# Attention in rounds of four head pairs: new instruction lists and new PSUM banks

## What was changed

Only `ORDER` and `BANKS` differ. No job is added or taken away except that a `hot` job (four transposes of a constant, 19 of them in all) may stand elsewhere. TensorE's list now has, from pair 4 on, rounds of four pairs: four `transposes`, four `scores` of the next four pairs, two `sum`s (four pairs), then full-array work; from about pair 56 on, and in two rounds before, the pattern is broken. The lists of the other engines follow the same rounds, and nearly every job has another bank. Counted in the two lists of TensorE:

| unbroken runs in TensorE's list | before | after |
|---|---|---|
| of `scores` and `transposes` (64 rows) | 45 | 22 |
| of `sum` (64 columns) | 23 | 17 |
| of full-array work, after one of these | 39 | 22 |

The start also changes: `scores.0` stands behind five `lntA`, five `qkv` sets and four `mean` jobs, where it stood behind three, three and two. A part of the diff:

```diff
 ORDER = {
     "PE": """
-        hot.14 qkv0.2 vwo.2 lntB.0 aout.1 qk.0 qk.1 qk.2 scores.0 scores.1 scores.2 lntF.1 qk.3 v3.0 gF0.1 qk.4 gF1.1 qk.5 qk.6
-        gF2.1 v2.0 mean.2 scores.3 scores.4 scores.5 qk.7 v1.0 v0.0 dnF.1 transposes.0 transposes.1 transposes.2 dbF.1
-        transposes.3 scores.6 scores.7 sum.1 sum.3 lntB.1 lntA.3 aout.2 v3.1 qk.8 qk.9 qk.10 qk.11 qkv1.3 v0.1 transposes.4
-        transposes.5 transposes.6 scores.8 scores.9 transposes.7 sum.5 scores.10 scores.11 sum.7 lntF.2 qk.12 qk.13 gF2.2 v2.1
-        gF1.2 qkv0.3 qkv2.3 qk.14 transposes.8 scores.12 scores.13 transposes.9 gF0.2 otA.0 otB.0 mean.3 dnF.2 qk.15 vwo.3 dbF.2
-        v1.1 transposes.10 transposes.11 scores.14 scores.15 sum.9 sum.11 transposes.12 lntB.2 lntA.4 otr.0 aout.3 qk.16 v2.2
-        qk.17 qk.18 v0.2 transposes.13 scores.16 scores.17 sum.13 lntP.0 lntF.3 v3.2 qk.19 gP2.0 gF1.3 v1.2 transposes.14
...
+        qkv2.4 gF2.1 vwo.2 qkv0.4 qk.0 qk.1 v3.0 qk.2 qk.3 scores.0 scores.1 scores.2 scores.3 lntA.5 aout.2 dnF.1 qk.4 qk.5
+        qk.6 v2.0 dbF.1 qkv1.4 qk.7 v0.0 v1.0 vwo.3 transposes.0 transposes.1 transposes.2 scores.4 transposes.3 scores.5
+        scores.6 scores.7 sum.1 sum.3 lntB.1 mean.4 aout.3 qk.8 v3.1 qk.9 qk.10 lntF.2 qk.11 v0.1 otA.0 transposes.4
+        transposes.5 transposes.6 transposes.7 scores.8 scores.9 scores.10 scores.11 sum.5 sum.7 qk.12 gF2.2 gF0.2 otB.0 gF1.2
+        qk.13 otr.0 qkv2.5 lntF.3 v1.1 v2.1 vwo.4 qk.14 qk.15 transposes.8 transposes.9 transposes.10 transposes.11 scores.12
+        scores.13 scores.14 scores.15 sum.9 sum.11 lntP.0 dnF.2 gF0.3 qkv0.5 dbF.2 aout.4 gF1.3 gP2.0 lntA.6 qkv1.5 gP1.0 otA.1
...
     "DVE": """
...
+        pt1.4 pt1.5 pt1.6 pt1.7 mask.8 sign.4 mask.9 mask.10 lnsF.3 sum.5 sum.7 mask.11 inverse.8 qk.12 gF2.2 inverse.9
+        inverse.10 gF0.2 qk.13 gF1.2 otr.0 lntF.3 inverse.11 lnsP.0 qk.14 qk.15 pt1.8 pt1.9 pt1.10 pt1.11 mask.12 mask.13
...
 BANKS = {
...
-    "s0": "1344300732145476173661347560173561747557610737502316627352025050",
-    "s1": "6075172357500740034223034272004172153604403421761777560271276332",
+    "s0": "3143304257453176241237236437413217512071725716377602532576121547",
+    "s1": "5207175663202503067560451025564526344652346000411347461010042733",
...
-    "t0": "3566670462126601705753105353603241647554456255320434144111417162",
-    "t1": "0741241131354567076111234764335002754376722334563101363440765647",
+    "t0": "4672453226575215607560272177417354754732474710644321276236065754",
+    "t1": "2056670431400467314214536300265420612654562573255607104361256267",
...
-    "sum": "0501060303010601000603060204010706000106010603040406060404030507",
+    "sum": "0103060302040004060201060701020600040304060001060403020604000106",
```

More of the change, by code:

```diff
@@ L51 @@
     "PE": """
-        hot.0 hot.1 hot.2 hot.3 hot.4 hot.5 hot.6 lntA.0 hot.7 hot.8 qkv0.0 qkv1.0 qkv2.0 mean.0 hot.9 hot.10 hot.11 lntA.1
-        vwo.0 aout.0 hot.12 qkv2.1 qkv0.1 qkv1.1 lntF.0 mean.1 hot.13 gF0.0 gF1.0 gF2.0 bo.0 lntA.2 dbF.0 qkv2.2 qkv1.2 vwo.1
-        hot.14 qkv0.2 vwo.2 lntB.0 aout.1 qk.0 qk.1 qk.2 scores.0 scores.1 scores.2 lntF.1 qk.3 v3.0 gF0.1 qk.4 gF1.1 qk.5 qk.6
-        gF2.1 v2.0 mean.2 scores.3 scores.4 scores.5 qk.7 v1.0 v0.0 dnF.1 transposes.0 transposes.1 transposes.2 dbF.1
@@ L60 @@
-        qk.17 qk.18 v0.2 transposes.13 scores.16 scores.17 sum.13 lntP.0 lntF.3 v3.2 qk.19 gP2.0 gF1.3 v1.2 transposes.14
-        transposes.15 scores.18 scores.19 transposes.16 sum.15 gF0.3 qk.20 gF2.3 qkv0.4 qkv1.4 qkv2.4 qk.21 qk.22 scores.20
-        scores.21 transposes.17 dnF.3 gP0.0 otA.1 dbF.3 gP1.0 otB.1 transposes.18 scores.22 transposes.19 mean.4 qk.23 vwo.4
-        lntB.3 otr.1 lntA.5 sum.17 qk.24 scores.23 transposes.20 qk.25 sum.19 transposes.21 scores.24 scores.25 sum.21 aout.4
@@ L64 @@
[L64 to L82, removed]
+        hot.0 hot.1 hot.2 hot.3 hot.4 hot.5 hot.6 lntA.0 hot.7 hot.8 qkv0.0 qkv1.0 qkv2.0 hot.9 mean.0 lntA.1 hot.10 hot.11
@@ new lines @@
+        hot.12 vwo.0 qkv0.1 qkv2.1 qkv1.1 hot.13 aout.0 mean.1 bo.0 vwo.1 lntA.2 hot.14 hot.15 lntF.0 qkv0.2 qkv2.2 qkv1.2 gF1.0
+        gF2.0 lntA.3 gF0.0 aout.1 qkv0.3 mean.2 qkv1.3 dbF.0 hot.16 hot.17 lntA.4 qkv2.3 lntF.1 hot.18 mean.3 gF0.1 gF1.1 lntB.0
+        qkv2.4 gF2.1 vwo.2 qkv0.4 qk.0 qk.1 v3.0 qk.2 qk.3 scores.0 scores.1 scores.2 scores.3 lntA.5 aout.2 dnF.1 qk.4 qk.5
+        qk.6 v2.0 dbF.1 qkv1.4 qk.7 v0.0 v1.0 vwo.3 transposes.0 transposes.1 transposes.2 scores.4 transposes.3 scores.5
@@ new lines @@
+        lntB.2 gF2.3 mean.5 vwo.5 gP0.0 v2.2 v0.2 v3.2 qk.16 qk.17 qk.18 v1.2 qk.19 transposes.12 transposes.13 transposes.14
+        transposes.15 scores.16 scores.17 scores.18 scores.19 sum.13 sum.15 dnF.3 qk.20 dnP.0 dbF.3 qk.21 otB.1 qk.22 qk.23
+        transposes.16 transposes.17 transposes.18 transposes.19 scores.20 scores.21 scores.22 scores.23 sum.17 sum.19 lntB.3
+        otr.1 aout.5 qkv2.6 dbP.0 qk.24 v0.3 qk.25 qk.26 v2.3 lntP.1 qk.27 lntF.4 v1.3 transposes.20 transposes.21 transposes.22
@@ new lines @@
+        transposes.23 scores.24 scores.25 scores.26 scores.27 sum.21 sum.23 lntA.7 gF0.4 gF1.4 otA.2 gF2.4 gP0.1 qk.28 v3.3
+        qk.29 qk.30 qk.31 gP2.1 dnF.4 gP1.1 lntF.5 qkv1.6 dbF.4 otB.2 vwo.6 qkv0.6 transposes.24 transposes.25 transposes.26
+        scores.28 scores.29 transposes.27 scores.30 scores.31 sum.25 sum.27 otr.2 mean.6 lntB.4 gF1.5 dnP.1 gF2.5 gF0.5 v1.4
+        v0.4 qk.32 qk.33 qk.34 v2.4 lntP.2 qk.35 transposes.28 transposes.29 transposes.30 transposes.31 scores.32 scores.33
@@ new lines @@
+        scores.34 scores.35 sum.29 sum.31 gP0.2 qk.36 qk.37 gP2.2 qk.38 qk.39 otA.3 dnF.5 transposes.32 transposes.33
+        transposes.34 transposes.35 scores.36 scores.37 scores.38 scores.39 sum.33 sum.35 dbF.5 qkv0.7 otB.3 qkv2.7 qkv1.7 otr.3
+        gP1.2 v3.4 aout.6 lntB.5 otA.4 mean.7 lntP.3 v2.5 qk.40 qk.41 gP0.3 dbP.1 qk.42 v1.5 lntF.6 dnP.2 qk.43 gF0.6 dbP.2 v0.5
+        gF1.6 transposes.36 transposes.37 transposes.38 transposes.39 scores.40 scores.41 scores.42 scores.43 sum.37 sum.39
@@ new lines @@
+        gP1.3 gF2.6 gP2.3 qk.44 qk.45 qk.46 otB.4 qk.47 dnF.6 otr.4 transposes.40 scores.44 transposes.41 transposes.42 dbF.6
+        v3.5 vwo.7 transposes.43 scores.45 scores.46 scores.47 sum.41 sum.43 lntB.6 aout.7 dnP.3 qk.48 lntP.4 qk.49 v2.6 qk.50
+        qk.51 gP2.4 v1.6 transposes.44 transposes.45 transposes.46 transposes.47 scores.48 scores.49 scores.50 scores.51 sum.45
+        sum.47 lntF.7 gP1.4 gP0.4 otA.5 gF2.7 gF1.7 gF0.7 otB.5 qk.52 qk.53 qk.54 dbP.3 otr.5 v0.6 v3.6 qk.55 transposes.48
@@ new lines @@
+        transposes.49 transposes.50 transposes.51 scores.52 scores.53 scores.54 scores.55 lntP.5 dnF.7 sum.49 dbF.7 sum.51 dnP.4
+        gP0.5 otA.6 lntB.7 gP1.5 gP2.5 dbP.4 v0.7 qk.56 qk.57 qk.58 qk.59 v2.7 transposes.52 transposes.53 transposes.54
+        transposes.55 scores.56 scores.57 sum.53 sum.55 scores.58 scores.59 otB.6 qk.60 otr.6 qk.61 v3.7 scores.60 transposes.56
+        qk.62 scores.61 transposes.57 scores.62 v1.7 lntP.6 qk.63 transposes.58 transposes.59 scores.63 sum.57 sum.59
@@ L83 @@
+        transposes.60 transposes.61 gP0.6 transposes.62 transposes.63 sum.61 sum.63 pre0.0 out0.7 pre1.0 out1.7 gP1.6 gP2.6
+        dnP.5 lntP.7 gP1.7 gP2.7 gP0.7 dbP.5 dnP.6 dbP.6 dbP.7
     """,
     "ACT": """
-        lntA.0 qkv0.0 qkv1.0 w0.0 qkv2.0 dist.0 lntA.1 w5.0 vwo.0 w3.0 w4.0 w2.0 qkv2.1 qkv1.1 qkv0.1 lntF.0 gF0.0 w1.0 gF1.0
-        gF2.0 dist.1 lntA.2 qkv2.2 vwo.1 oh.0 lntB.0 qkv0.2 vwo.2 qkv1.2 exp0.0 lntF.1 exp1.0 exp1.1 gF0.1 exp0.1 gF1.1 exp0.2
-        exp1.2 gF2.1 v3.0 v2.0 hhF0.1 hhF1.1 hhF2.1 exp0.3 exp1.3 exp1.4 v1.0 v0.0 dnF.1 pt0.0 pt0.1 pt0.2 dist.2 exp0.4 pt0.3
@@ L88 @@
[L88 to L107, removed]
@@ L108 @@
-        exp1.58 sum.55 v0.7 exp0.57 exp0.58 v1.7 exp0.59 exp1.59 exp1.60 pt0.56 gP2.5 exp0.60 exp0.61 exp1.61 ot.6 pt0.57 pt0.58
-        exp0.62 exp1.62 pt0.59 exp1.63 exp0.63 hhP0.5 sum.57 v3.7 pt0.60 pt0.61 pt0.62 hhP2.5 pt0.63 sum.59 sum.61 gP1.5 sum.63
-        lntP.6 hhP1.5 gP1.6 dnP.5 gP2.6 gP0.6 lntP.7 hhP1.6 hhP2.6 gP0.7 hhP0.6 gP2.7 gP1.7 dnP.6
+        lntA.0 qkv0.0 qkv1.0 qkv2.0 w1.0 lntA.1 dist.0 w2.0 qkv0.1 vwo.0 qkv1.1 qkv2.1 dist.1 lntA.2 vwo.1 w0.0 lntF.0 w4.0 w5.0
+        qkv2.2 gF1.0 gF2.0 qkv0.2 gF0.0 lntA.3 qkv1.2 qkv0.3 dist.2 qkv1.3 lntA.4 lntF.1 qkv2.3 w3.0 gF0.1 gF1.1 lntB.0 dist.3
@@ new lines @@
+        gF2.1 vwo.2 qkv0.4 oh.0 qkv2.4 hhF1.1 hhF2.1 hhF0.1 v3.0 exp0.0 exp0.1 lntA.5 exp1.0 exp1.1 exp1.2 dnF.1 exp0.2 exp1.3
+        exp0.3 qkv1.4 v2.0 v0.0 vwo.3 v1.0 pt0.0 pt0.1 pt0.2 pt0.3 exp1.4 exp0.4 exp0.5 exp1.5 lntB.1 sum.1 sum.3 exp0.6 exp1.6
+        v3.1 exp1.7 exp0.7 lntF.2 dist.4 v0.1 pt0.4 pt0.5 pt0.6 pt0.7 exp0.8 exp1.8 exp1.9 sum.5 sum.7 exp0.9 exp1.10 gF2.2
+        exp0.10 ot.0 gF0.2 gF1.2 exp1.11 exp0.11 lntF.3 v1.1 qkv2.5 vwo.4 v2.1 hhF0.2 pt0.8 pt0.9 pt0.10 pt0.11 hhF1.2 hhF2.2
@@ new lines @@
```

(59 more changed lines are left out.)

103 lines of the change are left out of this document (61 added, 42 removed).

## The program it belongs to

```python
x = x + attn_a(layernorm(x))   # Q, K, V = sigmoid projections; spike-time weights from the means of Q and K; A @ V @ Wo + bo
x = x + ffn(layernorm(x))      # silu(x @ wg.T) * (x @ wu.T) @ wd.T, hidden 384, dequantised int weights
x = x + attn_b(layernorm(x))   # 16 heads of 64, causal softmax attention, out-projection
x = x + ffn(layernorm(x))      # the same weights again

# attn_b
scores = einsum('bhsa,bhta->bhst', q, k) / sqrt(64)
pattern = softmax(where(causal, scores, -1e5))
z = einsum('bhst,bhta->bhsa', pattern, v)
out = einsum('bsha,had->bsd', z, Wo) + bo
```

## Where the time went without the edit

| what | value |
|---|---|
| device time, median of 3 (range) | 319.6 us (319.6 to 320.65) |
| profiled execution: its own time | 320.58 us |
| its span | 318.7 us |
| TensorE matmul busy | 307.9 us (97%) |
| VectorE busy | 278.4 us (87%) |
| ScalarE busy | 249.7 us (78%) |
| GpSimd busy | 228.6 us (72%) |
| granted TensorE clock, all 40 slices | 9 (90% of full speed or more) |

### Its profile

The page is one execution under the profiler, slowest core; times in us unless marked ns, Lnnn a source line. Parts: engine busy times, 40 slices in busy tenths (PEclk is TensorE's granted clock), DMA queues, the critical chain, the costliest instruction groups (busy, mean ns, idle before and its releaser), DMA issues.

```text
span 318.7 us, 10095 instructions
## 1 busy us (share of the span) xinstructions
PE 307.9 (97%) x3186; PEld 268.4 (84%) x3186; DVE 278.4 (87%) x1117; ACT 249.7 (78%) x848; POOL 228.6 (72%) x305
## 2 busy tenths in 40 slices
...
## 3 DMA queue, kind: packets, MB, share of 16 engines
...
q10 hardware_dynamic: 288, 0.20, 0.2%
...
## 4 chain that ended last, share of the span: by engine, by line
PE 92%; POOL 2%; DVE 2%; ACT 2%; issue 1%; POOLq 0%; ACTq 0%
PE bank L606 14%; PE bank L583 9%; PE bank L399 9%; PE bank L571 8%; PE bank L400 8%; PE bank L401 7%; PE bank L568 6%; PE bank L459 4%; PE bank L460 3%; PE bank L469 3%; PE bank L417 3%; PE bank L448 2%; PE bank L527 2%; PE bank L526 2%; PE bank L528 2%; PE bank L430 1%
## 5 line engine op out<-in xcount | busy, mean ns | idle before, releaser
L1019 POOL TENSOR_TENSOR prob<-prob,row_inv 128x256 f32<-128x256 f32 (+1 forms) x128 | 102.9, 832 | 34.8 <-DVE row_inv L921 34.8
L719 ACT ACTIVATE prob<-neg_s,neg_max 128x256 f32<-128x256 f32 x128 | 64.2, 501 | 0.0
L717 ACT ACTIVATE prob<-neg_s,neg_max 128x128 f32<-128x128 f32 x128 | 50.8, 397 | 9.7 <-DVE neg_max L897 9.2
L897 DVE CUSTOM_DVE_ANT_0 neg_s<-bank,mask 128x256 f32<-128x256 f32 x128 | 53.8, 420 | 0.0
L606 PE MATMUL bank<-early,v 128*64 128x256 f32 (+1 forms) x512 | 46.7, 330 | 0.0
L931 DVE TENSOR_TENSOR qk<-bank,bqk 128x512 f32<-128x512 f32 x64 | 42.9, 685 | 2.0 <-PE bank L401 1.5
L606 PEld LDWEIGHTS bank<-early,v 128*64 128x64 f32 x512 | 31.9, 137 | 13.4 <-issue 3.0
L895 DVE CUSTOM_DVE_ANT_0 neg_s<-bank,mask 128x128 f32<-128x128 f32 x128 | 36.6, 286 | 4.3 <-PE bank L571 3.6
L571 PE MATMUL bank<-qk 64*128 64x256 f32 x256 | 38.4, 377 | 0.0
L399 PE MATMUL bank<-rt_hi,wqkv_hi 128*128 128x256 f32 x128 | 38.1, 298 | 0.0
L906 DVE COPY early<-bank 128x384 f32<-128x384 f32 x64 | 33.8, 551 | 3.5 <-PE bank L583 3.4
...
## 6 DMA issues: line engine op xcount, KB each, us to landing
...
```

What stands on the lines that cost most here:

```text
L717: nc.scalar.activation(prob[:, r, e, 0:P], neg_s[:, m % SCORE_BUFS, e, 0:P], ACT.Exp, bias=neg_max[:, q, 2 * e:2 * e + 1], scale=-1.0, acc ...
L719: nc.scalar.activation(prob[:, r, e, P:SC], neg_s[:, m % SCORE_BUFS, e, P:SC], ACT.Exp, bias=neg_max[:, q, 2 * e + 1:2 * e + 2], scale=-1. ...
L897: nc.vector.tensor_tensor_reduce(out=neg_s[:, m % SCORE_BUFS, e, P:SC], in0=S[:, P:SC], in1=mask[:], scale=-SCORE_SCALE, scalar=3e38, op0= ...
L1019: nc.gpsimd.tensor_tensor(pr, pr, inv, ALU.mult).then_inc(p_norm, 1)
```

## Forecast, written ahead of the run

TensorE, busy 97% of the span, was taken to bound the kernel. Fewer changes of tile shape (3.4, 3.5 and 0.9 us, about 7.8 us), less about 1 us for new waits, gave 312.8 us, range 307.5 to 319.5 us.

## On the chip

Change in run time: -1.5%.

| | before | after |
|---|---|---|
| device time, median of 4 | 319.61 us | 314.58 us |
| range | 319.60 to 320.65 us | 314.28 to 316.39 us |
| ratio (95% interval) | | 0.9847 (0.9804 to 0.9889) |
| profiled execution: its own time | 320.58 us | 316.39 us |
| its span | 318.7 us | 314.6 us |

The change made the kernel 5.0 us (1.5%) faster. The profiled execution after the change is the longest of its four. The reason lies in its last 10 us, where the granted clock was at 0.5 from 305.6 to 312.4 us; the other three had a mean clock of 1.0 and took 314.28 to 314.77 us.

A forecast was written before the change was run, and what follows sets the result against it.

The forecast's parts named there:

- What bounds the kernel: Whole span: TensorE, busy 97% and carrying 92% of the ending chain; gains can only come from between the matmuls.
- changes of tile shape: TensorE's list: fewer entries into full-array work save 3.4 us, into 64-row work 3.5, into sums 0.9; about 7.8 us.
- the take-back: Each round: TensorE runs into VectorE's evictions and four pairs must be normalised first; about 1 us of new waits.
- The other side: Some 16 rounds each wait 0.7 us on VectorE's masks or last normalisation, about 323 us; slower by over 0.5%: 0.14.

## Looking back

### Why the prediction was right in its cause and too large in its gain

The prediction was 312.8 us with a range of 307.5 to 319.5 us; the kernel took 314.58 us, 5.0 us less than before instead of the 6.8 us forecast.

**What bounds the kernel.** It said that TensorE sets the time, since it is busy 97% of the span and carries 92% of the chain that ended last, and that with no matmul removed a gain can only come from between the matmuls. This held from 55 us to the last sum, where the chain is TensorE almost alone in both traces: 22 matmuls added between full-array jobs lengthened the stretch from the first scores to the last sum by 2.4 us, 0.11 us for each. In the first 55 us it no longer held after the change: there the chain spends 10 us on TensorE, 22 us on GpSimd and 9 us on VectorE, and it comes back to TensorE only where the transposes of pair 3 have waited for the normalisation.

**The main cause: changes of tile shape.** It read from the chain that going from 64-row or 64-column work to full-array work costs 0.20 us and going back 0.15 us, counted 17, 23 and 6 changes fewer in TensorE's list, and summed 7.8 us. Counted between the first scores and the end of the last sum and priced at 0.145 and 0.195 us, the changes come to 17.3 us before and 9.8 us after: 7.5 us less. The stretch itself is 12.3 us shorter, and 6.2 us of that is work that moved ahead of it. The price of going from 64-row to full-array work and back was also measured by itself (that of the sums was only read from the chain). The same 22 matmuls, on banks that the next job takes anyway, took 319.18 us with all of them between full-array jobs and 326.29 us with all of them inside the 64-row stretches; between the first scores and the last sum the difference was 7.8 us, 0.35 us for each change there and back. In the chain one such matmul is 0.12 us in the first place and 0.31 us in the second, and the first scores matmuls behind it 0.42 instead of 0.22 to 0.28 us. The shorter time comes from fewer changes of tile shape on TensorE. The new banks were not tried without the new order; in the program they act through the waits for a bank, and the part of the stretch that holds the waits grew. The Trainium skill states in "TensorEngine Tiling (Array Packing)", section Key Properties, that a change of tiling mode drains the engine; the traces agree as far as a change costs 0.15 to 0.20 us each time.

**The step that was mis-sized: the take-back.** It took back about 1 us for new waits, on VectorE's evictions and on the normalisation of four pairs at once, and nothing for the start and the end. From the first scores to the last sum, what is left besides each job at its usual time and the changes grew by 1.4 us (6.6 to 8.0 us). The larger pieces are single waits and not one per round: 0.49 us around pair 3's transposes, with a wait for GpSimd's normalisation (the chain before has 0.27 us of idle time at the same place), 0.48 us at pairs 38 and 39, with a short wait for the same, 0.43 us behind a sum that stands alone. Another 0.3 us lies behind the last sum: TensorE has 0.6 us less real work there, and the chain of waits through the last output, layernorm and feed-forward hardly shortens with it (16.5 to 16.2 us, in a trace of the new lists with filler put back at the end, which kept its clock). In that trace the start is 6.8 us longer, as much as the work that moved into it (6.2 and 0.6 us). Together, minus 7.5, plus 1.4, plus 0.3 us gives minus 5.8 us, the difference of the spans of that trace (313.0 us) and of the one before (318.7 us).

That is 0.8 us more than the measured 5.0 us. Part of this lies in the moment at which TensorE reached full speed: in the trace before, TensorE's first transposes ran at half pace until 8.0 us, and the first layernorm behind them started at 7.98 us, in the other trace at 7.61 us. With equal starts the traces differ by 5.4 us, and the start of the new lists then costs 0.4 us more than the work in it. The profiled execution before took 1.0 us more than the median of its kernel, and such a start can be late by 1.0 us (6.96 to 8.02 us in eight traces); whether the faster executions began earlier no trace shows, and the last 0.4 us stay open.

**The tail, which the prediction did not look at.** The change took the filler jobs out of the idle places behind the last sum. In the profiled execution the granted clock is at 0.5 (1.2 GHz) from 305.6 to 312.4 us, after TensorE had idled 1.24 us ahead of one transposition and 0.93 us behind it, and the last 12 matmuls take 2.76 instead of 1.51 us. With four filler jobs put back there the clock stayed at 1.0 (2.4 GHz) in all four executions, but the median was 314.56 us, no other than without. So this accounts for one long execution of four and not for the missing gain.

**The other side.** It feared 0.7 us of waiting in each of about 16 rounds, 323 us in all. No wait of that kind shows in every round: four transposes and four scores in a row run, behind the first, at 0.37 to 0.44 and 0.65 us each, close to the pace of two in a row before. The two waits for the normalisation, at pair 3 and at pairs 38 and 39, are what came true of it.
